# A selective-scan layer with a routed expert network: step 0 in another order, expert pieces in pairs, and small VectorE work on GpSimd

**Trace summary.** One profiled execution on the slowest core, in us unless ns is written; L12 is line 12 of the kernel. 1 busy time (PEld: TensorE's weight loads), 2 busy tenths in 40 slices (PEclk: granted clock), 3 DMA queues, 4 the chain that ended last, 5 costly groups with the idle time before them and its releaser, 6 DMA issues.

```text
span 2309.9 us, 26879 instructions; the slowest of 8 cores (2292.1 to 2309.9 us)
## 1 busy us (share of the span) xinstructions
PE 1554.2 (67%) x8005; PEld 762.6 (33%) x8005; DVE 1970.2 (85%) x1287; ACT 1560.4 (68%) x2332; POOL 977.2 (42%) x357
## 2 busy tenths in 40 slices
PE   5543454342785787878788778786677787767856
PEld 3311122121442444444444444443222233223222
DVE  5477999995796897989889898999769888999896
ACT  3543454442994888888988999888466666666652
POOL 1044417550002043667747866781433232325431
PEclk9765656676897998988999989998787987879778
DMA  9748346879459232664335433641567545556543
GB/s 201 238 135 108 128 116 201 213 128 141 110 137 235 87 125 86 156 231 123 119 122 197 126 112 97 187 124 51 181 185 200 142 119 126 160 158 159 130 103 91
DMA packets 200495, 334.22 MB, mean 145 GB/s; under 512 B 100824, under 2 KB 127960, under 8 KB 193954
## 3 DMA queue, kind: packets, MB, share of 16 engines
q1 hardware_dynamic: 147282, 186.08, 26.6%
q0 software_dynamic: 36960, 117.35, 24.6%
q10 hardware_dynamic: 16112, 29.07, 3.4%
HBM read 329.88 MB, written 114.12 MB: 192 GB/s over the span
## 4 chain that ended last, share of the span: by engine, by line
DVE 26%; PE 25%; issue 21%; ACT 18%; DMA 4%; SPq 2%; another core or an unknown queue 2%; POOL 1%; ACTq 1%; DVEq 1%; POOLq 0%
PE P L366 24%; DVE W L1602 14%; ACT dA L1152 7%; DVE W L1629 5%; ACT L1152 2%; DVE W L1646 1%; DMA yzt<-yz_d 1%; ACT yo L1176 1%; SPq L403 1%; DVE delta L1609 1%; DMA Bb<-bc_d 1%; ACT xzh L1083 1%; ACT xc L1109 1%; DVE bst L1341 1%
## 5 line engine op out<-in xcount | busy, mean ns | idle before, releaser
L1602 DVE TENSOR_TENSOR_SCAN W<-dA,W 128x2055 bf16<-128x2055 f32 x256 | 1132.2, 4432 | 20.8 <-DVE W L1629 15.1
L1152 ACT ACTIVATE dA<-delta,aneg 128x512 f32<-128x512 f32 x1024 | 653.7, 711 | 150.5 <-DVE W L1602 143.4
L366 PE MATMUL P<-W,idb 128*128 128x512 bf16 x1024 | 276.0, 430 | 118.1 <-DVE W L1646 118.1
L1646 DVE TENSOR_TENSOR W<-W,Cb 128x8192 bf16<-128x8192 bf16 x64 | 283.2, 4425 | 7.8 <-DVE hcar L1639 2.0
L1873 POOL DMA_INDIRECT xg<-xs_d,ixx x78 | 280.7, 3599 | 21.0 <-issue 20.5
L1629 DVE TENSOR_TENSOR W<-u,Bb 128x8192 bf16<-128x8192 bf16 x64 | 282.7, 4417 | 1.1 <-DMA Bb<-bc_d 1.0
L1866 POOL DMA_INDIRECT xs_d<-xn,ixs x64 | 192.2, 3003 | 182.7 <-DVE base L1452 166.8
L1873 POOL DMA_INDIRECT y<-y_d,ixy x64 | 212.6, 3322 | 104.4 <-PE P L366 84.6
L366 PE MATMUL P<-wo,yzt 128*128 128x512 bf16 x960 | 237.5, 410 | 6.4 <-ACT yzt L1222 6.4
L366 PE MATMUL P<-xw,wic 128*128 128x512 bf16 (+1 forms) x960 | 215.0, 378 | 13.8 <-DMA xw<-xnt_d 12.8
L366 PE MATMUL P<-w2a,hT 128*128 128x512 bf16 x560 | 150.8, 418 | 83.9 <-ACT yo L1176 68.4
(11 more groups left out here) (182 smaller groups left out, 2143.5 us busy)
## 6 DMA issues: line engine op xcount, KB each, us to landing
wic<-wic_d SPq DMA_DIRECT2D x112, 384.0 KB
y_d<-yo ACTq DMA_DIRECT2D x55, 512.0 KB
xf<-x SPq DMA_DIRECT2D x32, 512.0 KB, 7.7
Bb<-bc_d SPq DMA_DIRECT2D x8, 2048.0 KB
Cb<-bc_d SPq DMA_DIRECT2D x8, 2048.0 KB
w_d<-w_w POOLq DMA_DIRECT2D x16, 1024.0 KB, 24.1
yzt<-yz_d SPq DMA_DIRECT2D x28, 512.0 KB
xo<-x POOLq DMA_DIRECT2D x28, 512.0 KB
```

The source lines that it names most:

```text
L366: return pe.matmul(out, lhsT, rhs, start=first, stop=last, skip_group_check=True)
L1152: op = act.activation(apv(sb["dA"], ((k % 3) * 4 + m) * WS + 1, [[1, T]]), sb["delta"][:, (s % 2) * T:(s % 2 + 1) * T], AF.Exp, scale=sb[" ...
L1602: dve.tensor_tensor_scan(w, apv(sb["dA"], (k % 3) * 4 * WS, [[1, 4 * WS - 1]]), w, 0.0, ALU.mult, ALU.add).then_inc(*up("sc", k))
L1646: dve.tensor_tensor(w, w, apv(sb["Cb"], 0, [[T, NST], [1, T]]), ALU.mult).then_inc(*up("hc", s))
```

**Old kernel.**

| | us |
|---|---|
| median of 3 runs | 2338.26 (2327.81 to 2373.37) |
| profiled execution, time | 2311.44 |
| profiled execution, span of the slowest core | 2309.9 |
| VectorE busy | 1970.2 (85%) |
| ScalarE busy | 1560.4 (68%) |
| TensorE matmuls busy | 1554.2 (67%) |
| GpSimd busy | 977.2 (42%) |

**Task.**

```python
xn = layernorm(x)                                      # (8, 4096, 1024)
xi, z = split(swapaxes(xn @ in_proj_w.T, 1, 2), 2)     # 1024 channels each
xi, z = silu(dwconv4(xi)), silu(dwconv4(z))
dtr, Bm, Cm = split(x_proj(xi), [64, 80])
delta = softplus(dtr @ dt_proj_w.T + dt_proj_b)
for t in range(4096):                                  # 16 states a channel
    h = exp(delta[t] * A) * h + (delta[t] * xi[t]) * Bm[t]
    y[t] = sum(h * Cm[t]) + D * xi[t]
s = concat(y, z) @ out_proj_w.T
# expert network: top 2 of 8 experts by sigmoid score, and a shared one
e = sum(gate[k] * (gelu(xn @ W1[k] + b1[k]) @ W2[k] + b2[k]))
e = e + gelu(xn @ Ws1) @ Ws2
out = x + s * silu(e)
```

**Modification.**

- Step 0: its four tails, four scans, the routing and the dbx and first scan of step 1 are put in another order on VectorE, and the projections, exponentials, loads and stores around them on the other engines. The ranks of the first routing batch come ahead of the next chunk's projection on TensorE.
- The casts of the expert weights to bf16 are issued with whole rows of 4096 elements in place of halves of 2048.
- Two pieces go together: W1 of both, then the Gelu of both at the start of ScalarE's next filler, then W2 two pieces behind. W1 uses two of four PSUM banks in turn. The gathers of W1 move accordingly.
- From step 2 on, u = delta * xc, all heads and the tails after the first chunk, and all gate diagonals, are computed by GpSimd, in `gp_small` at the start of a step or ahead of a long wait in the step before.

```diff
+            sp_z(sp, 0, 4)
+            sp_z(sp, 0, 5)
+            sp_window(sp, 1)
+            sp_z(sp, 0, 6)
+            sp_wic(sp, 1, 0)
+            sp_z(sp, 0, 7)
             sp_wic_store(sp, 2)
             sp_wic_store(sp, 3)
-            for j in range(4, 8):
-                sp_z(sp, 0, j)
-            sp_wic(sp, 1, 0)
-            sp_window(sp, 1)
...
+            if j % 2 == 0:
+                if j >= 2:
+                    pe.wait_ge(*at("gel", j - 2))
+                else:
+                    pe.wait_ge(*at("xte", NT - 1))
+            elif j >= 3:
+                pe.wait_ge(*at("yoh", j - 2, 1))
             else:
-                pe.wait_ge(*at("xte", NT - 1))
+                pe.wait_ge(*at("xte", NT - 2))
+                pe.wait_ge(*at("rm", 19, 4))
+                pe.wait_ge(*at("gte", 4))
...
         def pe_piece(pe, j):
-            if j >= 1:
-                pe_w2(pe, j - 1, 0)
+            if j >= 2:
+                pe_w2(pe, j - 2, 0)
             pe_xt(pe, j + 1, 0)
-            pe_w1(pe, j)
-            if j >= 1:
-                pe_w2(pe, j - 1, 1)
+            if j % 2 == 0:
+                pe_w1(pe, j)
+            if j >= 2:
+                pe_w2(pe, j - 2, 1)
             pe_xt(pe, j + 1, 1)
+            if j % 2 == 1:
+                pe_w1(pe, j)
 
         def pe_final(pe, t):
...
+            pe_ip(pe, 0, 4)
             pe_dt(pe, 1)
             for i in (3, 4):
                 for t in (2 * i, 2 * i + 1):
                     pe_R(pe, t)
                 for t in (2 * i, 2 * i + 1):
                     pe_gate(pe, t)
-                pe_ip(pe, 0, i + 1)
+            pe_ip(pe, 0, 5)
...
+        pend = []
+
+        def act_pend(act):
+            while pend:
+                act_gelu(act, pend.pop(0))
+
         def act_piece(act, j):
-            if j >= 1:
-                act_yo(act, j - 1, 0)
+            if j >= 3:
+                act_yos(act, j - 3)
+            if j >= 2:
+                act_yo(act, j - 2, 0)
             act_pt(act, j + 1, 0)
             if j >= 2:
-                act_yos(act, j - 2)
-            act_gelu(act, j)
-            if j >= 1:
-                act_yo(act, j - 1, 1)
+                act_yo(act, j - 2, 1)
             act_pt(act, j + 1, 1)
+            if j % 2 == 1 or j == NPC - 1:
+                pend.extend((j - 1, j) if j % 2 == 1 else (j,))
...
+            act_exps(act, 0, 2)
             act_ipe(act, 0, 5)
-            act_gexp(act, 0)
             act_cve(act, 0, 4)
-            act_exps(act, 0, 2)
             act_ipe(act, 0, 6)
+            act_exps(act, 0, 3)
             act_cve(act, 0, 5)
-            act_exps(act, 0, 3)
+            act_rs(act, 5)
             act_ipe(act, 0, 7)
             act_cve(act, 0, 6)
+            act_exps(act, 1, 0)
             act_cve(act, 0, 7)
+            act_exps(act, 1, 1)
...
+        def gp_head(gp, cc, j):
             if j >= 2:
-                dve.wait_ge(*at("cv", cc, 2 * j - 3 if j != 6 else 8))
-                dve.wait_ge(*at("tl", cc - 1, j))
+                gp.wait_ge(*at("cv", cc, 2 * j - 3 if j != 6 else 8))
+                gp.wait_ge(*at_tl(cc - 1, j))
             else:
-                dve.wait_ge(*at("cv", cc - 1, 2 * j + 13))
-                dve.wait_ge(*at("tl", cc - 1, j + 6))
-            dve.tensor_copy(apv(sb["xzh"], (j % 2) * 2 * 516, [[516, 2], [1, 3]]),
+                gp.wait_ge(*at("cv", cc - 1, 2 * j + 13))
+                gp.wait_ge(*at_tl(cc - 1, j + 6))
+            gp.tensor_copy(apv(sb["xzh"], (j % 2) * 2 * 516, [[516, 2], [1, 3]]),
                            apv(sb["xtail"], j * 6, [[3, 2], [1, 3]])
                            ).then_inc(*up("hd", cc, j))
 
-        def dve_tail(dve, cc, j):
-            dve.wait_ge(*at("ipe", cc, 2 * j + 1))
-            if cc >= 1:
-                dve.wait_ge(*at("hd", cc, j))
-            dve.tensor_copy(apv(sb["xtail"], j * 6, [[3, 2], [1, 3]]),
+        def gp_tail(gp, cc, j):
+            gp.wait_ge(*at("ipe", cc, 2 * j + 1))
+            gp.wait_ge(*at("hd", cc, j))
+            gp.tensor_copy(apv(sb["xtail"], j * 6, [[3, 2], [1, 3]]),
                            apv(sb["xzh"], (j % 2) * 2 * 516 + 512, [[516, 2], [1, 3]])
-                           ).then_inc(*up("tl", cc, j))
+                           ).then_inc(*up("tlg", cc, j))
+
+        def gp_u(gp, k):
+            cc, g = k // 8, k % 8
+            gp.wait_ge(*at("dl", k))
+            gp.wait_ge(*at("dbx", k - 2))
+            if g == 0:
+                gp.wait_ge(*at_xs(cc))
+            gp.tensor_tensor(sb["u"][:, (k % 2) * T:(k % 2 + 1) * T],
+                             sb["delta"][:, (k % 2) * T:(k % 2 + 1) * T],
+                             sb["xc"][:, ((cc % 2) * 8 + g) * T:((cc % 2) * 8 + g + 1) * T],
+                             ALU.mult).then_inc(*up("ug", k))
...
+        given = set()
+
+        def gp_small(gp, s):
+            if s in given:
+                return
+            given.add(s)
+            if 1 <= s and (s - 1) // 8 + 2 < NCH:
+                gp_tail(gp, (s - 1) // 8 + 1, (s - 1) % 8)
+            if s // 8 + 1 < NCH:
+                gp_head(gp, s // 8 + 1, s % 8)
+            if 2 <= s + 1 < NS:
+                gp_u(gp, s + 1)
...
+            if k >= 2:
+                return
...
-        def dve_dg(dve, t):
-            if t >= NT:
-                return
+        def gp_dg(gp, t):
             p = t % 2
-            if t == 0:
-                dve.wait_ge(*at("yos%d" % ((NPC - 1) % 2), NPC - 1))
-                dve.wait_ge(*at("yos%d" % (NPC % 2), NPC - 2))
-            if t >= 2:
-                dve.wait_ge(*at("og", t - 2))
+            gp.wait_ge(*at("rm", 12, len(BATCHES) - 1, 1))
             for k in range(2):
-                op = dve.tensor_scalar(sb["dg"][:, p * 256 + k * 128:p * 256 + (k + 1) * 128],
+                op = gp.tensor_scalar(sb["dg"][:, p * 256 + k * 128:p * 256 + (k + 1) * 128],
                                        sb["idb"][:, :], sb["wk"][:, k * NT + t:k * NT + t + 1], None,
                                        ALU.mult)
             op.then_inc(*up("dg", t))
...
             dve_scan(dve, 0, 0)
-            for s in range(NS):
-                if s >= 1:
+            dve_tail(dve, 0, 4)
+            dve_scan(dve, 0, 1)
+            dve_tail(dve, 0, 5)
+            dve_scan(dve, 0, 2)
+            dve_gap0(dve, 0)
+            dve_tail(dve, 0, 6)
+            dve_scan(dve, 0, 3)
+            dve_hc(dve, 0)
+            dve_tail(dve, 0, 7)
+            dve_route_b(dve, 0)
+            dve_dbx(dve, 1)
+            dve_scan(dve, 1, 0)
+            dve_norm(dve, 10)
+            dve_norm(dve, 11)
+            dve_close(dve, 2)
+            for s in range(1, NS):
+                if s >= 2:
                     dve_scan(dve, s, 0)
-                else:
-                    for j in range(4, 8):
-                        dve_tail(dve, 0, j)
                 dve_cc(dve, s + 1)
-                if s // 8 + 1 < NCH:
-                    dve_head(dve, s // 8 + 1, s % 8)
                 dve_gap0(dve, s)
                 dve_scan(dve, s, 1)
-                if s // 8 + 2 < NCH:
-                    dve_tail(dve, s // 8 + 1, s % 8)
...
                 e = k // 2 - 1
                 nm = ("w1", "w2")[k % 2]
                 gp.dma_start(out=ap[nm + "_d"][e * 128:(e + 1) * 128, 0:4096].rearrange(
-                                 "r (a b) -> r a b", b=2048),
+                                 "(a r) b -> r a b", a=2),
                              in_=ap["w_" + nm][e * 128:(e + 1) * 128, :].rearrange(
-                                 "r (a b) -> r a b", b=2048)).then_inc(*up16("cw_" + nm, e))
+                                 "(a r) b -> r a b", a=2)).then_inc(*up16("cw_" + nm, e))
...
+        def gp_scatter(gp, b, s):
             t0, n = BATCHES[b]
             gp.wait_ge(*at("rm", 18, b, 1))
             for t in range(t0, t0 + n):
+                if t == t0 + (n // 2 if b >= 1 else 3):
+                    gp_small(gp, s + 1)
...
+        def gp_piece(gp, j, s, half):
             if j == NSH - 2:
                 gp_w1(gp, NSH)
                 gp_x(gp, NSH)
                 return
-            gp_w1(gp, j + 1) if j >= NSH else None
             gp_x(gp, j + 2)
-            gp_w2(gp, j) if j >= NSH else None
+            if j >= NSH and j % 2 == 0:
+                gp_w1(gp, j + 1)
+            if j >= NSH:
+                gp_w2(gp, j)
+            if j >= NSH and j % 2 == 1:
+                if half == 1:
+                    gp_small(gp, s + 1)
+                gp_w1(gp, j + 1)
...
+            gp_small(gp, 0)
             for s in range(NS):
+                gp_small(gp, s)
```

More of the change, by code:

```diff
@@ L286, in at_nrm, with at_u, at_tl @@
             return at("nrm", t)
+        def at_u(k):
+            return at("u", k) if k < 2 else at("ug", k)
+        def at_tl(cc, j):
+            return at("tl", 0, j) if cc == 0 else at("tlg", cc, j)
         def x_columns(t):
@@ L843, in pe_w1 @@
```

(102 more changed lines are left out.)

1 line of the change is left out of this document (removed).

**Estimate beforehand.** VectorE was taken to set the pace, ScalarE close behind; 25 + 48 + 13 + 20 + 10 + 10 = 126 us gained, less 30 for GpSimd and pairs, gave 2242 us, range 2190 to 2295.

**Effect.** Run time went up by 4.4%.

The changed kernel takes 2434.83 us (2431.59 to 2435.85, 4 runs) against 2333.03 us before. The ratio is 1.0443, with a 95% interval of 1.0406 to 1.0479. The forecast was 2242 us. Some runs of the kernel before, two of the kernel with W1 moved and one of the kernel with the exponentials moved had one die at a lower clock and took longer; ratios, and the times of those two kernels, leave such runs out.

A forecast was written before the change was run, and what follows sets the result against it.

The forecast's parts named there:

- the price of the pairs: ScalarE: pairs halve 55 Gelu table loads and about as many back to Exp, some 70 us busy time; 10 us gained.
- The strongest counter-case: Expert pairs: late weight gather exposes 10 us on each of 20 pairs, 200 us against 126 gained, 2410 us; slower 0.04.
- Step 0: Step 0 on VectorE: scans, products and the next step's first scan fill gaps of waiting tail copies; 25 us gained.
- Work taken from VectorE: VectorE: 62 product calls go, 48 us; 64 gate diagonals, about 13 us; tails let one scan slip forward, 20 us.
- 10 for TensorE: TensorE: its 143.8 us of waits for the diagonals were taken as mostly off the path; 10 us gained.
- Taking the tails off VectorE: VectorE outside step 0: tails wait 131.4 + 32.8 + 16.8 us, but only one scan slips forward; 20 us gained.
- The allowance of 30 us for GpSimd and pairs: Taken off the gains: 30 us for GpSimd's product time, which no row shows, and for the pairs' later weight gather.
- Casts in longer rows: Expert weight casts: counted as nothing, though a 37.24 us wait for xT amid the casts could shrink or grow.

**Why the prediction was wrong.**

**The main cause.** Each expert piece is a first matmul (W1), a Gelu on ScalarE and a second matmul (W2), whose output ScalarE evicts. The pairing put off the Gelus of two pieces to the start of ScalarE's next filler. W2 of the first of them stands at the head of TensorE's filler too, so it waits for the Gelus (for both, since its output goes to the PSUM banks that the second Gelu reads), ScalarE waits for W2 to evict it, and every exponential behind it in ScalarE's order comes late to VectorE. TensorE waited 148.0 us for Gelu outputs in the stage of the pieces and VectorE 263.4 us for exponentials, where the kernel before shows none for Gelus and 0.2 us for exponentials. With the Gelus of a pair taken as soon as its second W1 is done, and nothing else altered, TensorE's wait for them was 7.0 us in all and the kernel took 2266.1 us in place of 2434.83, and 0.9789 (0.9723 to 0.9854) of the kernel before. How much of the loss went through TensorE's lower clock in that stage (0.83 of full speed granted, in place of 0.88; 0.87 with the Gelus at once) no run separates.

**Where the forecast failed.** The step that failed is the price of the pairs. It took them as a gain on ScalarE (half the table loads, 70 us of busy time, 10 us of the end), and put their cost, with GpSimd's, at 30 us. They cost 153.8 us. The count held: Gelu loads went from 55 to 28 and the loads back to Exp from 91 to 64, 54 loads of 1.283 us, 69 us. But a kernel with these loads saved and the Gelus at once was no faster, within the interval, than one with the pairs undone (0.9789 and 0.9806 of the kernel before), and here they were paid with a handover between two engines that had been free. Before, a Gelu stood one piece ahead of the W2 that reads it. The code showed both ends, the Gelus held for the next filler and W2 two pieces behind, and I read them as a shift of two equal lags. They are not equal: the Gelus wait for the next filler, and W2 stands first in that filler.

**The strongest counter-case was the right place at the wrong price.** It named the pair, but by its W1 gather, which waits for a Gelu that comes later: 10 us on each of 20 pairs, 200 us, 2410 us. The time fell near that by luck, for another reason. TensorE waited 24.2 us for those gathers. With the later W1 gathers left out the kernel took 2391.45 us, 43 us less (one run). With W1 moved behind both halves of W2 it took 2400 us, 34 us less. And the shared pieces, which gather nothing, lost 10 us in each of three steps. The chance of 0.04 for slower was too small for a path whose price I had written down as 200 us.

**Step 0: about right.** Forecast 25 us. On the slowest cores the product with C of step 10 starts 26.9 us earlier (535.5 to 508.6 us), by the medians of all cores 19 us. Some of that belongs to the products taken from VectorE in these steps. The product with C of step 0 starts 37 us earlier; 10 us of it come back in step 1, where VectorE waits 6.3 us for the next delta, and some in step 2 on most cores.

**Work taken from VectorE: sized too high.** The product and the diagonals were to take 48 + 13 us off VectorE. Its busy time fell by 26.0 us (1970.2 to 1944.2), and with the pairs undone by 14.5 (to 1955.7). The instructions did go, 42.9 us of products and 13.3 us of diagonals by their rows. But those that stayed got longer beside the busier GpSimd: with the pairs undone, the scans 1149.4 us in place of 1132.2, the two small copies of the carried state 37.4 in place of 19.7. The forecast had no such term.

**The tiles: the right size from the wrong term.** From step 46 to 63 the kernel gains 41.0 us. The forecast's terms make an estimate of 36 there (17 products at 0.8 us, 13 for the diagonals, 10 for TensorE). But VectorE's busy time there falls only from 513.3 to 508.9 us. What shrank is its idle time, from 60.7 to 24.1 us. Its waits for TensorE's output tiles fell from 22.8 to 0.4 us and those for delta from 16.2 to 5.7 us. TensorE's wait for the diagonals fell from 143.8 us in all to 16.3, though it now waits for other things there. That wait was forecast as mostly off the path and worth 10 us; the trace points there for most of the gain, but no run moved the diagonals alone.

**The pieces: nothing arrived.** Even with the Gelus at once the piece stage (step 10 to 46) takes 1212.1 us against 1165.7 on the slowest core, 27 us more by the medians of all cores. VectorE there waits 121.9 us for exponentials and 34.8 us for delta where it had waited 103.8 us at the tails. Taking the tails off VectorE moved the wait to the next instruction that ScalarE feeds. VectorE's busy share of 93% (1300 to 1600 us in the kernel before) had hidden that. With pairs undone the stage is longer too, by 39.5 us on the slowest core and 23 us by medians. Which of GpSimd's doings makes this is not settled. GpSimd is busy 747.5 us there in place of 560.1 and the weight gathers are late (121.2 us of TensorE's waits are for W2's weights, against 35.1 before), but no run isolated them.

**The allowance of 30 us for GpSimd and pairs** was the one guess without a row behind it. GpSimd's part in the piece stage was perhaps of that order; the pairs cost 153.8 us (2434.83 against 2281.01 with pairs undone), and 212 us alone in the kernel before.

**Casts in longer rows: nothing seen,** as forecast; no run isolated them. A cast's median from issue to landing was 24.1 us before and 25.8 after, and the longest wait of TensorE for xT 37.24 and 28.0 us.

**What to carry to other kernels.**

When work is batched to save a switch, follow the first consumer and ask how much stands between the batch and it in each engine's order. A batch run at once saved the same 54 table loads as one put off to the next slot, and was 168.7 us faster, yet hardly faster than no batch at all (2266.1 and 2281.01 us). Before taking work off the busiest engine, ask two things in each stage. What do its waits turn into? The tail's wait was only the first on a chain. And what does the engine that takes the work do to it? Of some 61 us to be saved, VectorE's busy time fell by 14.5 to 26 us. A wait for small work can be worth more than the work: the diagonals cost VectorE 13.3 us, and TensorE waited 143.8 us for them.

**What the runs showed of the hardware.**

GpSimd's small operations stretch when VectorE scans. The product of delta and xc takes 1.15 us on GpSimd when VectorE is idle and up to 5.2 us when it starts beside a scan; the mean over all 62 is 2115 ns. GpSimd's timeline in the changed kernel, then VectorE's:

```profile
601.52 5.08 POOL L1625 TENSOR_TENSOR u<-delta,xc 128x512 bf16<-128x512 f32 x1 [2.32 <-DVE delta L1673]
...
1259.84 1.15 POOL L1625 TENSOR_TENSOR u<-delta,xc 128x512 bf16<-128x512 f32 x1
```

```profile
601.23 4.43 DVE L1666 TENSOR_TENSOR_SCAN W<-dA,W 128x2055 bf16<-128x2055 f32 x1
605.83 0.80 DVE L1705 COPY hcar<-W 128x16 bf16<-128x16 bf16 x1 [0.17 <-DVE W L1666]
```

The product ends at 606.60, 0.94 us after the scan's end at 605.66: it stood until the scan was over. Then it held VectorE in turn, whose copy of the carried state took 0.80 us, where the kernel before has 0.17. The mean of that copy rose from 175 to 363 ns, which gives part of the saved product back. Scans are held too: with the pairs undone their mean is 4510 ns in place of 4432. The Trainium skill, "SBUF — State Buffer", section "Who interferes with whom", says that a VectorE instruction with two SBUF inputs contends with a GpSimd instruction that reads SBUF, and that whichever issues first holds the shared ports for its whole length. The scan has two such inputs, and these rows agree.

GpSimd's part of an indirect DMA does the same. In the changed kernel the ones that began beside an idle VectorE took 1.00 us on average (80 of them), and those that began in a scan 4.05 us (107), or about the rest of the scan and 1 us. So a gather's issue is not cheap in a kernel whose VectorE scans all the time:

```profile
1291.43 1.48 POOL L1947 DMA_INDIRECT w1b<-w_d,ixw  x1 [7.45 <-ACT hT L1221]
1293.18 4.10 POOL L1940 DMA_INDIRECT xg<-xs_d,ixx  x1 [0.27 <-issue]
1297.55 0.97 POOL L1940 DMA_INDIRECT xg<-xs_d,ixx  x1 [0.27 <-issue]
```

VectorE's scan ran from 1292.07 to 1296.50: the middle gather stood through it, and the last ran in VectorE's wait.
